# Weighted sums of attention: main keys and rest of the keys in one slot, squares two slots later

### Which function is being tuned?

```python
def cross_attention(x, ctx):                 # per batch, after a layer norm of x
    q, k, v = project(x, Wq, bq), project(ctx, Wk, bk), project(ctx, Wv, bv)
    s = softmax(einsum('blhd,bmhd->blmh', q, k) * 0.25, axis=2)   # 154 keys
    res = einsum('blmh,bmhd->blhd', s, v)
    return res / sqrt(sum(s * s, axis=2))[..., None]

x = x + cross_attention(layernorm(x), ctx)
x = x + experts(layernorm(x))                # 8 experts, 1024 tokens each, gelu between two layers
```

### Which lines change?

The quad's first slot now has the waves of main keys and of the rest, one directly behind the other; its second slot has no wave, and its third has the squares, which end the accumulation. The number of matmuls and their operands stay. At the end of attention the last quad's main keys and rest come ahead of the turns of the three quads before it, and the squares behind them.

```diff
--- before.py
+++ after.py
@@ -1002,31 +1002,35 @@
                 pe.matmul(SCB[n % 2][:, :], ks[:, pair, part * P:(part + 1) * P],
                           qs[parity][:, pair, :], start=True, stop=True).then_inc(score_full, 1)
 
-            def weighted(quad, r):
+            MAIN, SQUARES, REST = range(3)
+            WAVES = ((MAIN, REST), (), (SQUARES,))
+
+            def weighted(quad, part):
 
                 base = tally.n.get("exp_done", 0)
-                if r == 0:
+                if part == MAIN:
                     tally.wait(o_copied, tally.n.get("o_copied", 0))
                 for j in range(4):
                     h = 4 * quad + j
                     to = OB[32 * j:32 * j + 32, :]
-                    if r == 0:
+                    if part == MAIN:
                         n = TILES.index((j // 2, j % 2))
                         tally.wait(exp_done, base + n + 1)
                         pe.matmul(to, vmain[:, h, :], ex[:, (quad % 2) * 6 + n, :], start=True,
                                   stop=False)
-                    elif r == 1:
-                        tally.next(sq_done)
-                        pe.matmul(to, cf[:, C_SUM:C_SUM + 32], sq[:, (quad % 2) * 4 + j, :],
+                    elif part == REST:
+                        n = TILES.index((j // 2, 2))
+                        tally.wait(exp_done, base + n + 1)
+                        pe.matmul(to, vrem[:, h, :], ex[:, (quad % 2) * 6 + n, :],
                                   start=False, stop=False)
                     else:
-                        n = TILES.index((j // 2, 2))
-                        tally.wait(exp_done, base + n + 1)
-                        last = pe.matmul(to, vrem[:, h, :], ex[:, (quad % 2) * 6 + n, :],
+                        tally.next(sq_done)
+                        last = pe.matmul(to, cf[:, C_SUM:C_SUM + 32], sq[:, (quad % 2) * 4 + j, :],
                                          start=False, stop=True)
-                if r == 2:
+                if part == REST:
+                    tally.add(exp_done, 6)
+                if part == SQUARES:
                     last.then_inc(av_done, 1)
-                    tally.add(exp_done, 6)
                     tally.add(o_copied)
 
             def outputs_turned(t, parity):
@@ -1120,7 +1124,8 @@
                     if slot == 3 and parity == 0:
                         tally.wait(v_ready, tally.n["v_ready"])
                     if quad > 0 or has["finish"]:
-                        weighted((quad - 1) % NQUAD, r)
+                        for part in WAVES[r]:
+                            weighted((quad - 1) % NQUAD, part)
                     if k is not None:
                         scores_for_maxima(k + 3, k + 4)
                     if has["prepare"] and slot == 8:
@@ -1151,12 +1156,11 @@
                                          wr[:, d, :], start=(d == 0), stop=(d == KD - 1))
                 return last
 
-            weighted(NQUAD - 1, 0)
-            for quad in (0, 1):
+            weighted(NQUAD - 1, MAIN)
+            weighted(NQUAD - 1, REST)
+            for quad in range(NQUAD - 1):
                 last_outputs(quad)
-            weighted(NQUAD - 1, 1)
-            last_outputs(2)
-            weighted(NQUAD - 1, 2)
+            weighted(NQUAD - 1, SQUARES)
             last_outputs(3)
 
             tally.next(x2n_ready)
```

### What does the profiler show before the change?

One profiled execution on the slowest core, in us unless ns is written; L12 is line 12 of the kernel. 1 busy time (PEld: TensorE's weight loads), 2 busy tenths in 40 slices (PEclk: granted clock), 3 DMA queues, 4 the chain that ended last, 5 costly groups with the idle time before them and its releaser, 6 DMA issues.

```text
span 788.3 us, 13856 instructions
## 1 busy us (share of the span) xinstructions
PE 702.8 (89%) x4463; PEld 506.2 (64%) x4464; DVE 581.1 (74%) x1293; ACT 370.4 (47%) x715; POOL 402.3 (51%) x434
## 2 busy tenths in 40 slices
PE   4699999899989989621798999999999999999996
PEld 3344445445544533520578889798897988979896
DVE  4856887978887866678597694976949769497661
ACT  3357586677757667352152351523515235152430
POOL 1045485757656576222417538275382763727415
PEclk9689999999999999555699999999999999999999
DMA  8553455458243561300305525255252452524303
GB/s 220 137 136 92 106 166 126 112 144 221 80 119 91 145 214 29 113 0 0 107 1 127 94 89 69 65 124 96 86 70 63 121 98 84 72 64 121 47 9 45
DMA packets 58693, 76.88 MB, mean 98 GB/s; under 512 B 7168, under 2 KB 46080, under 8 KB 58624
## 3 DMA queue, kind: packets, MB, share of 16 engines
q1 hardware_dynamic: 46368, 59.64, 27.7%
q0 software_dynamic: 12288, 16.79, 12.6%
HBM read 38.12 MB, written 16.78 MB: 70 GB/s over the span
## 4 chain that ended last, share of the span: by engine, by line
PE 76%; DVE 13%; issue 4%; POOL 4%; ACT 1%; DMA 1%; SPq 0%; DVEq 0%; POOLq 0%; ACTq 0%
PE bank L1290 23%; PE bank L1274 23%; PE bank L983 5%; PE bank L1002 5%; PE bank L1020 3%; PE bank L1016 3%; PE bank L967 3%; PE bank L1025 3%; DVE copies L1624 2%; DVE maxes L1397 2%; PE bank L1253 2%; PE bank L1040 2%; PE bank L954 1%; DVE kst L1363 1%; POOL sq L1847 1%
## 5 line engine op out<-in xcount | busy, mean ns | idle before, releaser
L1290 PE MATMUL bank<-w2s,hid 128*128 128x256 f32 x1536 | 193.2, 285 | 6.5 <-issue 6.4
L1290 PEld LDWEIGHTS bank<-w2s,hid 128*128 128x128 f32 x1536 | 186.5, 192 | 9.8 <-issue 9.5
L1274 PE MATMUL bank<-xt,w1s 128*128 128x512 f32 x768 | 188.7, 400 | 1.5 <-DVE xt L1762 1.5
L1847 POOL TENSOR_TENSOR sq<-ex 128x512 f32<-128x512 f32 x128 | 140.3, 1112 | 88.6 <-ACT ex L719 88.1
L1274 PEld LDWEIGHTS bank<-xt,w1s 128*128 128x128 f32 x768 | 142.9, 190 | 33.0 <-issue 1.9
L899 ACT ACTIVATE hact<-bank,b1c 128x512 f32<-128x512 f32 x128 | 88.2, 689 | 113.4 <-DVE hid L1778 57.7
L1397 DVE TENSOR_REDUCE maxes<-bank 128x3 f32<-128x462 f32 (+1 forms) x192 | 102.1, 580 | 24.3 <-PE bank L983 23.8
L1932 POOL TENSOR_TENSOR carrier<-carrier 128x1 f32<-128x1 f32 x72 | 35.8, 498 | 160.0 <-DVE tok_next L1739 118.4
L1952 POOL DMA_INDIRECT out_dram<-y,tok_now x64 | 100.0, 1562 | 13.8 <-issue 11.2
L1778 DVE TENSOR_TENSOR hid<-hact,hid 128x512 fp32r<-128x512 f32 x128 | 94.6, 739 | 1.2
L719 ACT ACTIVATE ex<-bank 128x512 f32<-128x512 f32 x128 | 72.5, 591 | 28.9 <-PE bank L1002 28.5
(11 more groups left out here) (189 smaller groups left out, 889.5 us busy)
## 6 DMA issues: line engine op xcount, KB each, us to landing
qs<-qhi SPq DMA_DIRECT2D x64, 128.0 KB, 2.6
w1raw<-w_dram SPq DMA_DIRECT2D x8, 1024.0 KB, 8.2
w2raw<-w_dram SPq DMA_DIRECT2D x8, 1024.0 KB, 5.4
ks<-kst SPq DMA_DIRECT2D x96, 48.0 KB, 1.9
xc<-x_dram SPq DMA_DIRECT2D x8, 512.0 KB, 3.8
qs<-qlo SPq DMA_DIRECT2D x32, 128.0 KB, 2.5
xr<-x_dram SPq DMA_DIRECT2D x8, 512.0 KB, 5.2
out_dram<-x SPq DMA_DIRECT2D x8, 512.0 KB, 5.5
```

Source lines behind the costliest of these rows:

```text
L1274: last = pe.matmul(HIDB[k % 4][:, :], w1s[a][:, at:at + P], xt[b][:, d, h * CT:(h + 1) * CT], start=(i == 0 and d == 0), stop=(i == 2 and ...
L1290: last = pe.matmul(YB[n % 2][:, 0:D], hid[a][:, m, n * P:(n + 1) * P], w2s[b][:, m * D:(m + 1) * D], start=(m == 0 and i == 0), stop=(m == ...
L1847: pool.tensor_tensor(sq[:, (quad % 2) * 4 + 2 * i + part, :], e, e, ALU.mult)\
```

### How fast was the old version?

| what | value |
|---|---|
| median time of three runs | 792.56 us |
| the profiled execution's own time, and its span | 790.17 us, 788.3 us |
| TensorE busy with matmuls | 702.8 us, 89% of the span |
| VectorE, ScalarE, GpSimd busy | 581.1, 370.4, 402.3 us |
| TensorE busy from 230 to 265 us of the span | 35.00 of 35 us |
| TensorE busy from 265 to 300 us | 31.67 of 35 us |
| one exponential of main keys (L719) on ScalarE | 0.591 us |
| one maximum over a bank (L1397) on VectorE | 0.580 us |

### What was predicted before the run?

The prediction took TensorE as the limit in attention; its terms (+2.5, +3, -3.5, -1.0 and -0.7 for the last chunk's early quads and attention's end) summed to about +0.3 us, giving 792.5 us, range 788.0 to 796.5.

### What happened to the run time?

The edit cost 1.0% of the run time.

The changed kernel took 800.46 us (median of four runs), the kernel before 792.18 us beside it. The ratio is 1.0102, with a 95% interval from 1.0073 to 1.0131: slower by 1%, outside the forecast range of 788.0 to 796.5 us. One of the four runs, 906.73 us at a granted clock of 0.73 where the others had 0.94, is in that median but not in the ratio, and without it the median is 800.30 us.

The account below looks back on a forecast made before the run.

Parts of the forecast that it names:

- The saving of 0.33 us in a quad: Attention quads where TensorE never waits: fewer full-width/32-column changes gain 0.13 us on waves and 0.20 on score products.
- Where the second slot had filling work: Quad 3 of the three chunks that project keys: forecast gain, -1.0 us in all.
- The wait for the query half: Quad 0, six chunks: maxima's products need ScalarE's second query half, so this point comes 0.33 to 0.45 us later, about +2.5.
- Quad 3 without filling work: Five chunks' quad 3: second slot has only two scores, the next two wait for exponentials, some 0.6 us each, +3 us.
- -3.5 us in quads 1 and 2: Quads 1 and 2 of seven chunks: gain 0.33 plus 0.17 us a chunk, the first quad with maxima counted at half.
- the half of the gain that I had given them: First quad with maxima: it presses on VectorE's three banks, so only half its gain was counted, 0.17 us.
- The strongest way to a slower kernel: Quads 1 and 2: VectorE's banks and exponentials take back the gain, only stalls remain, about 797 us; slower by over 0.3%: 0.27.

### Why was the prediction wrong?

The cause of the 1% is that the wave taken out of each quad's second slot had been cover. While TensorE ran it, ScalarE finished the projected queries or the exponentials, and VectorE and GpSimd finished the maxima. With the two waves in one place TensorE saved matmul time (702.8 to 700.1 us busy) and then stood still for 10.7 us more: 3.9 for the negative maxima (VectorE's last work on a chunk's maxima), 3.6 for the second half of the projected queries, which ScalarE reads out of its bank, and 3.2 for exponentials. Attention ended 8.27 us later, and the medians differ by 8.1 (800.30 against 792.18 us).

- **The saving of 0.33 us in a quad, from fewer changes between full-width and 32-column matmuls: right in kind.** The pair of waves takes 1.86 us where two apart took 1.98, so 0.12 of the forecast 0.13; the other 0.20, from the score products, was not measured by itself. Where the second slot had filling work, the projection of keys, quad 3 gained 0.49 to 0.67 us, more than forecast (-1.83 us in three, against -1.0). The Trainium skill, TensorEngine Tiling (Array Packing), Key Properties, says that a change of tiling mode drains TensorE; the trace is in line with that, with 0.89 and 0.97 us for the two waves of a pair against 0.99 for one alone, but it does not show a drain as such.
- **The wait for the query half, forecast +2.5 us: right, a little low.** The first product for maxima came 0.37 us later after its quad's first wave (6.80 us in place of 6.43), where 0.33 to 0.45 was forecast, and it starts 0.04 us after ScalarE ends the query half. Quad 0 of six chunks measured +2.87 in all, 0.48 to 0.62 each in five of them; the sixth shows 0.08, since the kernel before ran more of that quad at half clock.
- **Quad 3 without filling work, forecast +3 us in five quads: right, a little low.** It measured +3.52; the second pair of scores waits 0.54 us for an exponential.
- **The step that failed is "-3.5 us in quads 1 and 2".** I had put them at 7 x (0.33 + 0.17), as if VectorE could take back no more than half a gain, and they measured +4.20 up to chunk 6, 7.7 us off, which is nearly the whole miss. About 0.9 us of that is a stretch at half clock; with the new order in quads 1 and 2 alone, where no such stretch fell into them, they measured +3.26. With the new order in quads 1 and 2 alone the kernel took 797.11 us, 0.59% more than before; in quads 0 and 3 alone 796.68 us, 0.61% more.
- **In quad 2 it was a held instruction.** I had seen that VectorE's banks press, but not that the maxima end in an op that GpSimd can hold. Without a wave between them the scores of slots 7 and 8, and so GpSimd's two squares, follow closely, and VectorE's 0.20 us negation, which used to fall between the squares, ends only 0.05 us after GpSimd is done: 0.66 to 1.04 us in seven of seven chunks, with TensorE waiting behind it. With those two squares cut to 16 columns the op took 0.195 us, the wait fell from 3.9 to 0.3 us, quad 2 from +2.28 to -1.39 us, and the kernel took 798.19 us, 0.66% over the kernel before in place of 1.02% (the 95% intervals of the two overlap).
- **In quad 1 VectorE's three banks took more than the half of the gain that I had given them.** It measured +0.07 to +0.10 us in five of seven quads, some 0.41 from the full gain of 0.33. With the maxima over half the keys and the short squares quad 1 gained 0.14 to 0.20 us, and with the short squares alone nothing, so VectorE's load accounts for about 0.24 of the 0.41. What keeps the rest was not tried; a wait of 0.25 us for a bank was still there.
- **The strongest way to a slower kernel, 797 us, had the right mechanism and too small a size.** It let quads 1 and 2 lose their gain; it did not let them lose time.

The Trainium skill, SBUF — State Buffer, Who interferes with whom, says that a VectorE `tensor_scalar` in a two-port mode and a GpSimd instruction shut each other out of a shared pair of ports, the one that starts first holding it for its whole length. What was measured fits this: GpSimd's square was running each time, VectorE's negation ended 0.05 us behind it, and with the squares short it was not held. No trace shows the ports, or the mode in which the negation ran.

### What carries over to other kernels?

Work on the busiest engine that stands between a producer and its consumer is also the time in which other engines hand over; before moving it, list for each place what has to finish meanwhile, and count the distance from its end to its first use. Here a forecast saving of 0.33 us a quad was spent on waits of 0.3 to 0.9 us wherever nothing else filled the hole. The list has to hold the small ops as well, and what the shift makes coincide: two squares that moved together held a 0.2 us negation, and that alone cost 3.7 us over seven chunks.

### What did the runs show of the hardware?

VectorE's negation of 64 numbers a partition, SBUF to SBUF, took 0.20 us with GpSimd idle and never ended before GpSimd when begun under one of its two-input ops (0.65 to 1.04 us, fourteen of fourteen in the two kernels in which this happened).

TensorE's granted clock can fall after a wait of some 2.5 us, and does not always: of the ten waits of 2.49 to 2.74 us for VectorE's maxima in five traces, five were followed by a stretch at half clock. Both rows show stretches of 2 us at the same place, chunk 3's start, where TensorE had waited behind VectorE (us, TensorE busy, ..., granted clock, DMA share, GB/s). The kernel after, whose wait of 2.69 us ended at 156.33, then the kernel with the short squares, whose wait of 2.49 us ended at 153.70:

```profile
156.00:158.00 2.00, 1.67 (x10) 1.31 (x11) 2.00 (x5) 0.92 (x2) 0.45 (x2) 1.00 0.43 93
```

```profile
154.00:156.00 2.00, 2.00 (x7) 1.59 (x7) 1.77 (x4) 0.87 (x2) 0.41 (x1) 0.50 0.71 158
```

The clock stayed at 2.4 GHz in the first and was at 1.2 in the second, whose quad took 15.18 us where it had been 14.03. Two chunks later it is the other way round: the kernel after has a granted clock of 0.79 from 228 to 236 us, and its quad there is 1.00 us longer than in the kernel before, while the kernel with the short squares stays at 1.00 from 226 to 234. So single stretches at these places move by about a microsecond for reasons that are not the change's; the readings above rest on the chunks that agree.
